# Decay tables loaded in two parts and a new order of loads on the SyncE queue, in an attention and FFN layer on 8 cores

## The edit

The three decay tables of a group were one load, issued when both the second (`logits`) and the first readers of the buffer's old content were done. They are now two: E and E squared, one DMA for each head, wait for the score multiplications (`t_dve`) and `ek`; the third table waits for the logits (`f_dve`) and has its own semaphore. The order of SyncE's queue is written anew.

```diff
             else:
-                eng.wait_ge(tab_in[g % 2], 16 * (g // 2))
+                eng.wait_ge(tab_in[g % 2], 32 * (g // 2))
...
             def load_decay(g):
+                sp.wait_ge(t_dve, counts(g - 1)[8])
+                sp.wait_ge(ek_pool, counts(g - 1)[8])
+                for hh in range(HH):
+                    sp.dma_start(tabs[g % 2][:, 3 * hh:3 * hh + 2, :], table_of(g, hh, 0, [VEC, 2])).then_inc(tab_in[g % 2], 16)
+
+            def load_third(g):
                 sp.wait_ge(f_dve, counts(g - 1)[8])
-                sp.wait_ge(ek_pool, counts(g - 1)[8])
-                src = bass.AP(tensor=vec_d.tensor, offset=g * HH * 3 * VEC + 1, ap=[[1, P], [VEC, 3 * HH], [1, N]])
-                sp.dma_start(tabs[g % 2][:, 0:3 * HH, :], src).then_inc(tab_in[g % 2], 16)
+                sp.dma_start(tabs[g % 2][:, 2:3 * HH:3, :], table_of(g, 0, 2, [3 * VEC, HH])).then_inc(third_in[g % 2], 16)
...
+            load_weights(1)
+            store_decay()
             load_wo(1)
             load_v(1)
-            store_decay()
-            load_weights(1)
             first_tables(0, 0, 2)
+            load_v(3)
+            load_v(2)
             load_weights(2)
-            load_v(2)
             store_third()
-            load_v(3)
             first_tables(1, 0, 2)
             load_v(4)
+            load_v(5)
             first_tables(0, 2, 3)
             store_rope(0)
             load_weights(3)
-            load_v(5)
             load_rope(2)
+            load_rope(3)
+            load_wo(0)
             first_tables(1, 2, 3)
-            load_wo(0)
-            load_rope(3)
             load_decay(2)
             store_rope(1)
             load_weights(4)
             load_rope(4)
+            load_third(2)
             load_decay(3)
+            load_third(3)
             load_rope(5)
-            load_wo(2)
             store_rope(2)
             load_weights(5)
             load_decay(4)
             load_weights(6)
             load_rope(6)
+            load_wo(2)
             load_v(6)
+            load_third(4)
+            load_wo(3)
+            load_third(5)
             load_decay(5)
-            load_wo(3)
+            load_wo(4)
+            load_decay(6)
+            load_weights(7)
             load_rope(7)
-            load_weights(7)
-            load_decay(6)
             load_v(7)
+            load_third(6)
             load_wo(5)
-            load_wo(4)
             load_decay(7)
+            load_third(7)
             load_wo(6)
             load_wo(7)
...
             def logits(g, hh, n):
-                if g < 2 and hh == 0 and n == 0:
-                    dve.wait_ge(first_tab[g][1], 32)
+                if hh == 0 and n == 0:
+                    if g < 2:
+                        dve.wait_ge(first_tab[g][1], 32)
+                    else:
+                        dve.wait_ge(third_in[g % 2], 16 * (g // 2))
```

More of the change, by code:

```diff
@@ L200, in build @@
         tab_in = [sem(f"tab_in{i}") for i in range(2)]
+        third_in = [sem(f"third_in{i}") for i in range(2)]
         rope_out = [sem(f"rope_out{k}") for k in range(ROPES - 1)]
@@ L368, in load_v, with table_of @@
                 sp.dma_start(w_raw[:, g % 2, V, :], wqkv_d[g][:, V, :]).then_inc(v_in[g % 2], 16)
+            def table_of(g, hh, k, some):
+                return bass.AP(tensor=vec_d.tensor, offset=((g * HH + hh) * 3 + k) * VEC + 1, ap=[[1, P], some, [1, N]])
             def load_decay(g):
+                sp.wait_ge(t_dve, counts(g - 1)[8])
[3 more added lines that the diff above has]
+            def load_third(g):
                 sp.wait_ge(f_dve, counts(g - 1)[8])
-                sp.wait_ge(ek_pool, counts(g - 1)[8])
-                src = bass.AP(tensor=vec_d.tensor, offset=g * HH * 3 * VEC + 1, ap=[[1, P], [VEC, 3 * HH], [1, N]])
-                sp.dma_start(tabs[g % 2][:, 0:3 * HH, :], src).then_inc(tab_in[g % 2], 16)
+                sp.dma_start(tabs[g % 2][:, 2:3 * HH:3, :], table_of(g, 0, 2, [3 * VEC, HH])).then_inc(third_in[g % 2], 16)
             def first_tables(g, k0, k1):
```

## The computation

```python
q, k, v = (cproj(Wq), cproj(Wk), cproj(Wv))          # complex, 16 heads of 64, x is layer-normed
qr, kr = q * phase, k * phase                        # rotary angles: cos and sin of t * omega
dt = abs(t[:, None] - t[None, :])
E = exp(clip(-mu * dt, -30, 0))                      # decay, one Toeplitz table per head
s = einsum('bihd,bjhd->bhij', qr, conj(kr)).real
V = sigma_sq / (2 * mu) * (1 - E * E) + (eta_sq + gamma_sq)
maha = max(qn[..., None] + E * E * kn[:, :, None, :] - 2 * E * s, 0) / V
logits = coef * log1p(maha / nu) - 0.5 * DH * log(V) # causal mask, softmax
out = einsum('bhij,bjhd->bihd', softmax(logits), v)  # then @ Wo
x = x + layernorm(attention(layernorm(x)))
x = x + layernorm(ffn(layernorm(x)))                 # silu(gate) * up, down
```

## The kernel as it stood

| | before |
|---|---|
| median of 3 runs | 276.14 us (274.96 to 276.43) |
| the profiled execution's own time | 277.48 us |
| its span, slowest core (2) | 275.7 us; all cores 272.8 to 275.7 us |
| mean granted TensorE clock, core 2 / core 0 | 0.964 / 0.979 |
| span of core 0 | 272.8 us |
| PE busy | 253.9 us (92%) |
| DVE / ACT / POOL busy | 215.5 / 225.4 / 172.0 us |
| DMA | 31.12 MB, mean 113 GB/s |

### Its profile

How to read it: one execution, slowest core, us unless ns; L and a number is a source line. 1 busy time by engine, 2 the same in 40 slices (tenths; PEclk the granted TensorE clock), 3 DMA queues, 4 the chain that set the end, 5 groups by cost and what they waited for, 6 DMA issues and landing times.

```text
span 275.7 us, 4975 instructions; the slowest of 8 cores (272.8 to 275.7 us)
## 1 busy us (share of the span) xinstructions
PE 253.9 (92%) x1538; PEld 194.7 (71%) x1538; DVE 215.5 (78%) x540; ACT 225.4 (82%) x454; POOL 172.0 (62%) x180
## 2 busy tenths in 40 slices
PE   4799999897998999988999999999989999999980
PEld 2377876665776786668667867866867899868980
DVE  3897668899899898869599898888986565685463
ACT  4758989899899989958698999999799888746640
POOL 3389899599797765838476688678556600023651
PEclk9959999999999999996899999999999999999995
DMA  5698857281363285459201940760260191000001
GB/s 138 185 126 219 156 99 186 108 215 43 121 178 148 90 227 138 160 181 209 84 0 25 229 168 0 138 207 0 60 207 3 54 300 33 2 1 2 0 12 65
DMA packets 14618, 31.12 MB, mean 113 GB/s; under 512 B 1296, under 2 KB 2560, under 8 KB 14592
## 3 DMA queue, kind: packets, MB, share of 16 engines
q1 hardware_dynamic: 13824, 28.44, 39.6%
q0 software_dynamic: 432, 2.36, 2.7%
q10 hardware_dynamic: 336, 0.01, 0.1%
HBM read 27.01 MB, written 3.79 MB: 112 GB/s over the span
## 4 chain that ended last, share of the span: by engine, by line
PE 60%; POOL 10%; issue 8%; ACT 8%; DVE 7%; DMA 5%; SPq 1%; POOLq 0%; ACTq 0%; DVEq 0%
PE pa L687 11%; PE ps L730 10%; PE py L774 9%; PE po L787 7%; PE pp L763 6%; PE pp L749 5%; DMA w_raw<-wqkv 4%; POOL wt L333 3%; POOL ek L533 3%; PE pa L699 2%; POOL sq L510 1%; PE pa L708 1%; DMA hp<-params 1%; SPq L390 1%; PE ps L863 1%
## 5 line engine op out<-in xcount | busy, mean ns | idle before, releaser
L533 POOL TENSOR_TENSOR ek<-tabs,kn 128x512 f32<-128x512 f32 (+3 forms) x64 | 58.8, 938 | 20.0 <-DMA tabs<-vec_d 10.2
L1581 DVE CUSTOM_DVE_ANT_0 lg<-lg,tabs,nco 128x512 f32<-128x512 f32 (+1 forms) x64 | 49.4, 795 | 2.6 <-ACT lg L1153 2.6
L687 PE MATMUL pa<-xt,wt 128*128 128x512 f32 x168 | 46.1, 413 | 0.8 <-ACT kn L1144 0.8
L730 PE MATMUL ps<-qk 64*128 64x512 f32 (+3 forms) x256 | 43.1, 455 | 3.0 <-DVE lg L1573 3.0
L1433 DVE TENSOR_TENSOR rm<-pa,tabs 128x512 f32<-128x512 f32 x56 | 37.5, 679 | 5.3 <-issue 2.8
L1558 DVE TENSOR_TENSOR ps<-ps,tabs 128x512 f32<-128x512 f32 (+3 forms) x64 | 30.4, 493 | 13.1 <-PE ps L730 12.5
L523 POOL TENSOR_TENSOR qk<-rm 128x512 f32<-128x512 f32 x28 | 36.4, 1319 | 0.6 <-DVE rm L1433 0.6
L510 POOL TENSOR_TENSOR sq<-sq 128x512 f32<-128x512 f32 x15 | 19.5, 1297 | 27.6 <-ACT sq L1136 27.5
L1161 ACT ACTIVATE pr<-lg,nmax 128x512 f32<-128x512 f32 (+1 forms) x64 | 35.7, 558 | 0.2
L687 PEld LDWEIGHTS pa<-xt,wt 128*128 128x128 f32 x168 | 30.4, 194 | 6.5 <-issue 0.6
L333 POOL TENSOR_TENSOR wt<-w_raw,wt 128x512 fp32r<-128x512 f32 x24 | 31.1, 1297 | 6.3 <-ACT wt L329 6.1
(11 more groups left out here) (205 smaller groups left out, 451.8 us busy)
## 6 DMA issues: line engine op xcount, KB each, us to landing
tabs<-vec_d SPq DMA_DIRECT2D x6, 1536.0 KB, 9.7
w_raw<-wqkv SPq DMA_DIRECT2D x7, 512.0 KB, 11.6
tabs<-rope_d SPq DMA_DIRECT2D x6, 512.0 KB, 6.0
w_raw<-wqkv SPq DMA_DIRECT2D x10, 256.0 KB, 7.6
wot<-wo SPq DMA_DIRECT2D x8, 256.0 KB, 3.4
tabs<-vec_d SPq DMA_DIRECT2D x4, 512.0 KB, 9.2
rope_d<-rope_w SPq DMA_DIRECT2D x7, 256.0 KB
tabs<-vec_d SPq DMA_DIRECT2D x4, 256.0 KB, 6.2
```

The lines of the kernel that those rows point to most:

```text
L533: pool.tensor_tensor(ek[:, m % 4, 0:w], tab(g % 2, hh, E2_T, w), kn[:, hh, 0:w], ALU.mult).then_inc(ek_pool, 1)
L687: last = mm(pa[r][:, :], wproj(g, z, kt, a, r * P, (r + 1) * P), xt[:, kt, b, :], start=(n == 0), stop=(n == 3 * KT - 1))
L730: last = mm(ps[hh][:, 0:w], qk[row, g % 2, 2 * Q + part, TILES[n] * P:(TILES[n] + 1) * P], qk[row, g % 2, 2 * K + part, 0:w], start=(part ...
L1581: dve.tensor_tensor_reduce(lg[:, hh, at(n)], lg[:, hh, at(n)], tab(g % 2, hh, T3_T, w), head_nco(g, hh, 0), 3e38, ALU.add, ALU.min, nmax[: ...
```

## Measured

The edit cost 1.3% of the run time.

The changed kernel takes 280.12 us, median of 4 runs (278.68 to 280.74), against 276.28 us (274.96 to 277.42, 4 runs) for the kernel before. The ratio is 1.0133, 95% interval 1.0073 to 1.0193: slower by 1.3%, about 3.8 us. The profiled execution of the changed kernel took 280.74 us; its slowest core, 7, spans 278.9 us.

A forecast was written before the change was run, and what follows sets the result against it. From 125 us on the chain that ended last was taken as almost all TensorE, one group of heads every 23.6 us. Sum: 276.1 - 3.5 (stall) + 1.0 (late rotary tables) = 273.6 us, range 270.8 to 276.6.

The forecast's parts named there:

- I count 1.0 us of it: Start, VectorE: group 2's rotary tables return 3.1 us later behind the early value load; 1.0 us of that counted as loss.
- The stall at group 5: ScalarE idle 3.13 us before copying group 5's raw weights at 122.20; weights should come about 4 us earlier, removing it.
- I count 3.5 for the slowest of eight: Gain from removing group 5's stall: up to 5.0 us on the slowest core, 2.1 at full clock, 3.5 counted.
- The 2.9 us of the low clock: Core 2, group after the stall: 26.52 us instead of 23.63, 2.9 us more, with the granted clock low.
- Splitting the table load should by itself bring almost nothing: Decay tables: GpSimd's 10.2 us of waits are outside the chain and no engine waited for its `ek`; almost no gain.
- The rival: Late rotary tables cost the full 3.1 us and a new output-weights wait takes back 2.1; about 277.1 us; slower: 0.15.
- The way to the other side: Full 3.1 us reaches group 1's scores, and a new wait takes the freed 2.1 back: about 277.1 us; slower: 0.15.
- its second part: A new wait in group 2's output weights, now behind group 6's rotary load, takes the freed 2.1 us back.
- the 2.1 taken back: The 2.1 us freed by removing group 5's stall, lost again to a new wait in group 2's output weights.

## Looking back

### Why the prediction was wrong

It said 273.6 us, faster, with a range of 270.8 to 276.6; measured were 280.12 against 276.28 us, slower and outside the range.

**The main cause.** One line of the new order, the early load of group 5's value weights, waits for a GpSimd subtraction and stands ahead of the third table of group 0 and of the store of the rotary tables. VectorE then waited up to 4.4 us at about 60 us for group 2's rotary tables, which come back from that store. Moved alone in the kernel before, the line cost 4.5 us on the slowest of the four cores of one die (278.6 against 274.1); on the other die of that chip it cost nothing (280.3 against 280.7), and why is not shown. With this line alone put back in the changed kernel, the time was that of the kernel before (276.9 against 277.6 on the same chip, ratio 0.998).

**The step that failed: "I count 1.0 us of it".** The prediction saw this line and that the tables would come 3.1 us later, and took a third of it. The delay was about right: the load of the rotary tables was issued 1.6 to 5.7 us later on the eight cores, 2.8 on average. What was mis-sized is what it costs, 6.3 us on the slowest core, and four things were missed. There was next to no slack where it counted: core 3 of the kernel before already waited 0.4 us for these tables, and on cores 1, 3 and 5, whose load was issued 2.3 to 3.4 us later, VectorE waited 3.6 to 4.4 us, also because it got there 0.4 to 1.5 us earlier than before. The store takes longer to reach DRAM with the value weights ahead of it: from its last issue to the load that waits for it, 12.1 to 15.0 us, against 11.6 to 12.4 in the kernel before and 11.8 to 12.4 with the line put back; core 7, with 5.7 us, has 2.7 of them from this. TensorE ran dry for 3.2 us and was then given half its clock, on core 7 for some 9 us. The Trainium skill, "TensorE: Matmul & The Clock Gate", Part 1, has the clock set by how busy TensorE has recently been; the trace agrees: 0.14 us busy in 3 us, and then a granted clock of 0.50. And the metric takes the worst of eight cores, while the waits ran from 0 to 4.4 us.

**The stall at group 5: "I count 3.5 for the slowest of eight".** The mechanism was right: the q/k weights were late because a load of output weights held the queue, and the idle time, 3.13 us on core 2, vanished on seven cores. In the kernel before, with only that load of output weights moved to where the change has it, the time went from 274.1 to 272.7 us on the slowest core of one die, 1.4 us and not 3.5. The 2.9 us of the low clock were counted for the metric, but only core 2 had lost so much: in the group after the stall cores 3, 4 and 6 lost 1.3 us, and cores 0, 1, 5 and 7, at full clock, took 23.3 to 23.4 us, so that they won back 0.2 to 0.3. When core 2 recovers, another is the slowest: that is my reading of the smaller gain.

**"Splitting the table load should by itself bring almost nothing".** Wrong, and in the costly direction: with the split alone, in the old order, the kernel took 280.1 us against 274.1 on the slowest core of one die. That GpSimd waited 10.2 us for tables and that nobody waited for it was read as: earlier tables are neutral. But these waits had kept GpSimd's multiplications out of the time in which VectorE does two wide logits. With the tables early they run together, and the logits take 1.75 + 1.62 us instead of 0.74 + 0.61; TensorE then waits 0.44 us for VectorE in each such group, and the group lasts 24.12 to 24.16 us instead of 23.63. On core 0 the group of the stall shrank from 25.58 to 24.12 us and the next grew from 23.30 to 24.14; by 195 us, 0.1 us was left of the gain. With a wait that keeps the two apart, and the value weights put back, the kernel took 274.06 us, 1.2% under the kernel before; without that wait it took 276.9. The Trainium skill, "SBUF — State Buffer", section "SBUF: two separate sides", says that VectorE, in an operation with two SBUF inputs, and a GpSimd operation that reads SBUF take one port pair in turn, each for a whole instruction. The trace fits: a logits of 0.74 us grew by 1.0 us beside an ek (GpSimd's multiplication) of about 1.2 us. The rest of the 6 us of the split alone is not taken apart by a run; three cores show a new wait of TensorE of 1.3 to 3.5 us, which is not in the changed kernel.

**How the parts add up.** Stall and split about cancel in the new order (276.9 against 277.6 us with the value weights put back), and the value weights add 4.5 us: together 3.8 us, which is what was measured. The numbers come from different chips, so that they agree this closely is partly luck.

**The rival.** The way to the other side named the full delay of the rotary tables, but priced it at 3.1 us without the clock; its second part, a wait for group 2's output weights, did not occur. Its 277.1 us is also not the sum of its terms: 273.6, plus 2.1 for the rest of the delay, plus the 2.1 taken back, is 277.8.

### What to carry to other kernels

In a queue that works in order, a load with an unmet wait delays all behind it; before one is moved forward, look at when its wait is met and at the first reader of what stands behind, and add the clock that an idle TensorE loses. An engine's wait that nobody pays for can be what keeps it off another engine's port, so earlier data can make that other engine slower. With eight cores, count the stall of the unluckiest one.

### What the runs showed of the hardware

- An operation of VectorE with two SBUF inputs took 1.75 instead of 0.74 us (128x512) and 1.62 instead of 0.61 us (128x384) beside GpSimd's multiplication of SBUF tables. Three of GpSimd's took 4.30 instead of 3.48 us.
- Round trips of tables by way of DRAM are long: the store of group 2's rotary tables was fully issued at 44.6 us, and the load that waits for it could be issued only at 59.36 us (core 7, changed kernel); in the kernel before it was 41.6 and 53.65 us. Over the eight cores it was 12.1 to 15.0 us in the changed kernel and 11.6 to 12.4 before.
- The changed kernel had waits between 0 and 4.4 us for the same load on the eight cores of one chip.
- After TensorE had been out of work for 3.24 us, its granted clock was 0.50, the 1.2 GHz level, from 69 to 78 us on core 7 of the changed kernel; after 3.27 and 3.26 us on cores 3 and 5 it was back at 1.00 from 75 us on.
